# Expert stage: plain row loads issued by ScalarE's queue, residual added by GpSimd

### Which function is being tuned?

```python
x = x + xattn(layernorm(x), ctx, Wq1, Wk1, Wv1, Wk2, Wv2, Wo, bo)   # 8 heads of 64, 512 keys
h = layernorm(x) * gamma + beta
shared = silu(h @ q(shared_w1).T) @ q(shared_w2).T                  # q: ternary weights, row scales
probs = softmax(h @ router_w.T); e = argmax(probs); top = max(probs)
routed = top * (silu(h @ q(expert_w1[e]).T) @ q(expert_w2[e]).T)
out = x + shared + routed
```

### What does the change do?

SP's loop keeps the transposing loads only. ScalarE's queue gets the plain loads (row number read, wait for the ring, issue): two ahead of its loop, then one for tile k+2 at the end of step k. The residual add moves from VectorE to GpSimd, ahead of the store of the same tile. VectorE now waits for a row's plain load and for the add of two tiles ago before it scales a result, and builds the store index of tile k-3 in step k, formerly that of tile k.

```diff
@@ -444,8 +444,6 @@
                 first = sp.value_load(start_i[0:1, a:a + 1], min_val=0, max_val=E * ROOM - P)
                 at_least(sp, e_up_full, a - ERING + 1)
                 sp.dma_start_transpose(e_ht[r], rows[bass.ds(first, P), HROW:REC].bitcast(F16)).then_inc(e_turned[r], 16)
-                at_least(sp, e_out, a - ERING + 1)
-                sp.dma_start(e_rec[r], rows[bass.ds(first, P), 0:HROW]).then_inc(e_loaded[r], 16)
 
         @block.gpsimd
         def _(pool):
@@ -570,6 +568,10 @@
             for a in range(SLOTS):
                 if a == 0:
                     pool.wait_ge(table_ready, 1)
+                pool.wait_ge(e_y, a + 1)
+                if a >= OUTS:
+                    pool.wait_ge(stored[a % OUTS], 16 * (a // OUTS))
+                g.tensor_tensor(e_res[a % OUTS], e_yv[a % 2], e_rec[a % ERING][:, RES:RES + D], ALU.add).then_inc(e_out, 1)
                 pool.wait_ge(e_out, a + 1)
                 pool.wait_ge(e_idx, a + 1)
                 g.indirect_dma_start(out=out, out_offset=bass.IndirectOffsetOnAxis(ap=slot_idx[:, a:a + 1].bitcast(U32), axis=0),
@@ -731,11 +733,25 @@
                 at_least(act, e_down_full, a - 1)
                 a_(e_gh[a % 2], e_gate[a % 2], ACT.Copy, scale=HSCALE).then_inc(e_g_hi, 1)
 
+            def load_row_rest(a):
+                r = a % ERING
+                first = act.value_load(start_i[0:1, a:a + 1], min_val=0, max_val=E * ROOM - P)
+                at_least(act, e_out, a - ERING + 1)
+                act.dma_start(e_rec[r], rows[bass.ds(first, P), 0:HROW]).then_inc(e_loaded[r], 16)
+
+            for i in range(2):
+                act.wait_ge(rows_out[i], 16 * TB * (B // 2))
+            act.wait_ge(pads_out, 16)
+            act.wait_ge(table_ready, 1)
+            for a in range(2):
+                load_row_rest(a)
             for k in range(SLOTS + 1):
                 if k >= 1:
                     tile_gate_hi(k - 1)
                 if k < SLOTS:
                     silu(k)
+                if k + 2 < SLOTS:
+                    load_row_rest(k + 2)
 
         @block.vector
         def _(dve):
@@ -1036,15 +1052,11 @@
 
             def scale_out(a, e):
                 dve.wait_ge(e_down_full, a + 1)
+                dve.wait_ge(e_loaded[a % ERING], 16 * (a // ERING + 1))
+                at_least(dve, e_out, a - 1)
                 v.scalar_tensor_tensor(e_yv[a % 2], OE[a % 2], e_rec[a % ERING][:, META:META + 1],
                                        row_scales[:, bass.ds(e, 1), :].rearrange("p a d -> p (a d)"),
                                        ALU.mult, ALU.mult).then_inc(e_y, 1)
-
-            def add_rest(a):
-                dve.wait_ge(e_y, a + 1)
-                if a >= OUTS:
-                    dve.wait_ge(stored[a % OUTS], 16 * (a // OUTS))
-                v.tensor_tensor(e_res[a % OUTS], e_yv[a % 2], e_rec[a % ERING][:, RES:RES + D], ALU.add).then_inc(e_out, 1)
 
             held = {}
             for k in range(SLOTS + 3):
@@ -1054,9 +1066,8 @@
                     scale_out(k - 3, held[k - 3])
                 if k < SLOTS:
                     gate_up(k, held[k])
-                    index(k)
                 if k >= 3:
-                    add_rest(k - 3)
+                    index(k - 3)
                 if 1 <= k <= SLOTS:
                     gate_low(k - 1)
 
```

### What did one profiled run look like?

The page is one execution under the profiler, slowest core; times in us unless marked ns, Lnnn a source line. Parts: engine busy times, 40 slices in busy tenths (PEclk is TensorE's granted clock), DMA queues, the critical chain, the costliest instruction groups (busy, mean ns, idle before and its releaser), DMA issues.

```text
span 869.3 us, 22036 instructions
## 1 busy us (share of the span) xinstructions
PE 689.0 (79%) x7664; PEld 478.6 (55%) x7664; DVE 692.3 (80%) x1334; ACT 575.4 (66%) x1252; POOL 573.2 (66%) x590
## 2 busy tenths in 40 slices
PE   0688879888989898979888888879897655388874
PEld 0445646555756566656656565656565433266552
DVE  2677978798989899898989898989897732478774
ACT  1488787777878787878787777677876612144442
POOL 2056676969688888879696969596979844133333
PEclk9999998998999898999998989898998765599998
DMA  7179979898998989897979997979898741366652
GB/s 241 43 196 189 185 137 179 141 188 150 178 169 152 182 153 184 152 184 144 185 141 190 145 184 145 178 136 195 149 164 151 140 86 37 77 142 148 148 146 45
DMA packets 390772, 132.08 MB, mean 152 GB/s; under 512 B 364665, under 2 KB 382982, under 8 KB 390664
## 3 DMA queue, kind: packets, MB, share of 16 engines
q1 hardware_dynamic: 386232, 117.96, 74.1%
q0 software_dynamic: 4432, 12.72, 4.7%
HBM read 26.26 MB, written 15.76 MB: 48 GB/s over the span
## 4 chain that ended last, share of the span: by engine, by line
POOL 27%; DVE 20%; PE 17%; issue 10%; DMA 10%; SPq 10%; ACT 5%; DVEq 0%; ACTq 0%; POOLq 0%
POOL p_hl L505 13%; DMA pt<-p_hl 7%; PE FB L308 7%; SPq L446 5%; DVE neg_max L806 4%; POOL g_hl L519 3%; PE S L1145 2%; POOL h L501 2%; POOL h L499 2%; PE O L308 2%; DVE gate L884 2%; SPq L448 2%; SPq L444 2%; POOL o_hl L510 2%; DVE tern L935 2%
## 5 line engine op out<-in xcount | busy, mean ns | idle before, releaser
L505 POOL TENSOR_TENSOR p_hl<-probs,p_hl 128x512 f16<-128x512 f32 x256 | 306.8, 1204 | 129.6 <-ACT p_hl L661 127.6
L654 ACT ACTIVATE probs<-S,neg_max 128x512 f32<-128x512 f32 x256 | 174.4, 681 | 45.9 <-POOL p_hl L505 23.3
L308 PE MATMUL O<-v_hl,pt 128*128 128x64 f16 x3072 | 134.1, 197 | 57.5 <-DMA pt<-p_hl 47.7
L661 ACT ACTIVATE p_hl<-probs 128x512 f16<-128x512 f32 x256 | 159.8, 624 | 21.7 <-DMA pt<-p_hl 21.5
L806 DVE TENSOR_REDUCE neg_max<-S 128x2 f32<-128x1024 f32 x128 | 155.6, 1216 | 20.6 <-PE S L1145 20.2
L308 PEld LDWEIGHTS O<-v_hl,pt 128*128 128x128 f16 x3072 | 123.1, 101 | 83.8 <-DMA pt<-p_hl 36.6
L308 PE MATMUL FB<-xt,w_hl 128*128 128x256 f16 x768 | 116.2, 303 | 18.5 <-DVE v_hl L802 6.2
L1145 PE MATMUL S<-k_hl,q_hl 64*128 64x512 f16 x768 | 113.0, 403 | 2.1 <-DVE v_hl L802 2.0
L308 PEld LDWEIGHTS FB<-xt,w_hl 128*128 128x128 f16 x768 | 75.4, 108 | 53.2 <-issue 15.4
L575 POOL DMA_INDIRECT out<-x_in,slot_idx x39 | 37.9, 971 | 79.1 <-DVE x_in L1047 77.7
L727 ACT ACTIVATE gate<-probs 128x512 f32<-128x512 f32 x39 | 24.6, 631 | 70.3 <-DVE probs L1024 70.3
(11 more groups left out here) (176 smaller groups left out, 1555.4 us busy)
## 6 DMA issues: line engine op xcount, KB each, us to landing
w_raw<-in_L_ffn_expert_w SPq DMA_DIRECT2D x16, 512.0 KB, 4.6
k_hl<-rows SPq DMA_DIRECT2D x39, 132.0 KB, 2.3
x_in<-in_x SPq DMA_DIRECT2D x16, 256.0 KB, 3.0
c_in<-in_ctx SPq DMA_DIRECT2D x16, 256.0 KB, 3.4
pt<-p_hl SPq DMA_TRANSPOSE x256, 3.6
rows<-rec SPq DMA_DIRECT2D x1, 2080.0 KB, 10.9
w_raw<-in_L_ffn_shared_w SPq DMA_DIRECT2D x2, 512.0 KB, 6.4
k_hl<-rows SPq DMA_TRANSPOSE x39, 3.0
```

What stands on the lines that cost most here:

```text
L308: last = nc.tensor.matmul(o, l, r, start=(start and n == 0), stop=(n == len(terms_) - 1))
L505: g.tensor_tensor(p_hl[u % 4][:, 1, :], probs[u % 3][:, :], p_hl[u % 4][:, 0, :], ALU.subtract)\
L654: a_(probs[u % 3][:, :], S2[u // 2 % 2][:, u % 2, :], ACT.Exp, bias=neg_max[:, u // 2 % 4, u % 2:u % 2 + 1], accum_out=sums[:, u % 32:u % ...
L661: a_(p_hl[u % 4][:, 0, :], probs[u % 3][:, :], ACT.Copy).then_inc(p_hi_ready, 1)
```

### What were the times without the change?

| what | value |
| --- | --- |
| time, median of 3 runs | 868.78 us (867.46 to 872.02) |
| the profiled execution: its time, span | 870.99 us, 869.3 us |
| first transposing row load begins, last indirect store begins | 748.35 us, 860.79 us |
| SP, one transposing load, one plain load (typical, expert stage) | 1.21 us, 0.44 us |
| VectorE, residual add (L1047), mean of 39 | 419 ns |
| GpSimd, indirect store (L575), mean of 39 | 971 ns |
| 780 to 800 us: busy TensorE, VectorE, ScalarE, GpSimd | 16.31, 16.19, 9.83, 6.80 us |
| 780 to 800 us: granted TensorE clock, DMA share | 1.00, 0.62 |

### What did the forecast say?

TensorE was to bound the expert stage once SP was freed: 38 steps times (2.66 - 2.35) gives 11.8 us off, the tail 1.5 to 2 us back, net about 10. Predicted 859.5 us, range 854 to 869.

### Faster or slower?

The kernel now needs 1.3% more time.

The kernel became slower: 881.53 us median (879.51 to 884.68), against 870.4 for the kernel before in the same comparison; ratio 1.0134, 95% interval 1.0086 to 1.0182. The forecast was 859.5 us with a range of 854 to 869.

The account below looks back on a forecast made before the run.

Parts of the forecast that it names:

- SP's queue had set the pace: Expert stage: SP's transposing loads follow one another at 2.66 us a tile; no arithmetic engine needs that long.
- 2.35 had been forecast: Expert stage after the change: us per tile, TensorE's 2.31 with a little loss, against 2.66 before, over 38 steps.
- 1.9 had been forecast: SP's queue without plain loads: repeats after about 1.9 us, running ahead until the ring of six is full.
- ScalarE has room for the loads: ScalarE per tile: two passes of 0.63 us plus a load issue partly under the Silu, about 2.0 us, below 2.31.
- The forecast's strongest way to a slower kernel: ScalarE's issue does not overlap its passes: period 1.26 + 1.2 to 1.4 us, kernel about 872; slower by over 0.5%: 0.12.
- together 2.1 to 2.2 us. Both fit, GpSimd barely: GpSimd per tile: stores repeating at 1.46 us plus an add of about 0.6, below TensorE's 2.31; ScalarE fits too.
- the tail: Last stores at the end: each 0.6 us later for the add; two or three tiles give 1.5 to 2 us back.

### Why was the prediction wrong?

**The main cause.** The added residual made GpSimd the engine that paces the expert stage. An add, the wait for it and a store took GpSimd 2.55 us a tile undisturbed, and 3.07 where the add ran beside VectorE's split of the gate, which read two tiles in SBUF; 23 of 39 adds took about 1.25 instead of 0.74 us. Each add started within 0.03 us of the end of the store ahead of it, so GpSimd never stood idle between two tiles: 38 times 2.55 is 96.9 us, the long adds hold 11.7 more and two long stores 0.9, and from the first to the last store it took 109.9 us, against 97.4 before. With one of the split's two inputs moved to PSUM, the only edit, all 39 adds took at most 0.753 us and the kernel 868.92 instead of 881.53 us. The difference of 12.6 us is close to the 11.7 of the long adds.

**Right: SP's queue had set the pace, and taking the plain loads off it frees it.** With the load move alone the kernel took 858.44 us against 870.7, TensorE held 88% of the chain in the steady stretch, and a tile took 2.40 us instead of 2.66; 2.35 had been forecast. In the changed kernel SP started its first seven transposing loads (758.52 - 746.77) / 6 = 1.96 us apart, five of the six steps 1.88 to 1.93; 1.9 had been forecast.

**Right: ScalarE has room for the loads.** With the loads moved and the add left on VectorE, the issue put 0.53 us between its two passes, which had been 0.04, and both were done before VectorE's next tile was there. The forecast's strongest way to a slower kernel was that ScalarE would not fit. The kernel did become slower, but by another engine: with the loads on ScalarE and the add on VectorE it was 1.5% faster.

**The step that failed: "together 2.1 to 2.2 us. Both fit, GpSimd barely".** This was the forecast's sum of an add and a store on GpSimd, held against TensorE's pace. It was mis-sized twice, even without any collision. The add was put at 0.6 us, half of a pass over 512 columns; it took 0.75. And a store that follows its own add starts 0.80 us after the add's end, where stores alone had 0.49 between them (the kernel before, at its end: 859.38 - 857.92 - 0.97): it waits for an add that was issued just before it, and that hand-over was not in the sum. 0.75 + 0.80 + 0.99 is 2.55, above the 2.40 that TensorE needs and hardly below SP's old 2.66. So the gain of the loads was spent even in the kernel without long adds, against the load move alone: 35 steps times (2.57 - 2.40) is 6 us, and the last three stores came some 1.1 us later each (2.56 instead of 1.45 apart), 3 us more; 868.92 - 858.44 = 10.5 was measured. With the add of the next tile put ahead of the store as well, the gap fell to 0.16, GpSimd waited for VectorE again, and the kernel took 861.78 us. Of the 22.0 us between the forecast of 859.5 and the measured 881.53, this step, with the tail, accounts for about 9.4 (868.92 - 859.5) and the collision below for 12.6.

**What was not in the forecast at all: the two engines hold each other up.** The sum gave GpSimd's add one length and no term for what VectorE does beside it. VectorE's split, started together with the add, lengthened it by 0.51 us. That happened once early and then in 22 tiles in a row. GpSimd was by then the slower one: in 24 tiles VectorE's scaling waited for an add, 22.1 us in all, since there are two result buffers, and so its split came to the same place of each tile, on top of the next add. With one of the split's inputs in PSUM the two still started together in 16 tiles, and the add took 0.74 or 0.75 us in each. The Trainium skill, "SBUF — State Buffer", section "Who interferes with whom", says that a VectorE instruction with two SBUF inputs contends with a GpSimd instruction that reads SBUF, and one with at most one SBUF input outside the two-port modes doesn't; the runs agree with both halves, an add of 1.25 us beside the split with two SBUF inputs and of 0.75 beside the split with one.

**The tail**, the last stores coming one after another, was foreseen, but too small: 0.6 us more for each late store, where 1.1 was measured (2.56 instead of 1.45 apart).

**Open:** that the two result buffers kept the collision in place is read from the waits; no kernel with a third was run. Why GpSimd's add gave way when both started together, and by 0.51 us, isn't shown either.

### What carries over to other kernels?

Before work is moved to an engine that looks idle (here GpSimd, 6.80 of 20 us busy), add up its repeat time in program order: every pass, the hand-over between a pass and the instruction that waits for it, and the issue of its DMAs, and hold it against the pace that the other part of the change is to reach, not against the old one. A pass on GpSimd has no fixed length beside VectorE: look for VectorE passes with two SBUF operands in the same stretch, and if there is PSUM to spare, put one of these operands there. A wait for a pass issued just before can be avoided by issuing the next tile's pass in between; here that took the gap from 0.80 to 0.16 us. And time the halves of a change apart: the load move alone took 858.44 us, and no kernel with the add on GpSimd was faster, 861.78 at best.

### What did the runs show that was not expected?

- VectorE's split of 0.68 us that started together with an add lengthened the add by 0.51 us (1.25 against 0.74), and was not lengthened itself. Moving one of the split's two inputs to PSUM removed this altogether.
- It goes the other way round as well: VectorE's index pass over 128x1, 0.15 us elsewhere, took 0.64 where GpSimd's store was under way, and ended 0.10 us after it (798.91 against 798.81).
- GpSimd's indirect store was held up too. In the kernel after it took 1.43 instead of 0.99 us where a split from SBUF began 0.12 us before it (VectorE and GpSimd, timeline at 776 us):

```profile
775.81 0.69 DVE L1045 SCALAR_TENSOR_TENSOR p_hl<-gate,p_hl 128x512 f16<-128x512 f32 x1
...
775.93 1.43 POOL L577 DMA_INDIRECT out<-x_in,slot_idx  x1 [0.80 <-DVE slot_idx L1050]
```

In the same kernel three stores where such a split began 0.11 to 0.26 us after them kept 0.99 us, so the order matters; with one input of the split in PSUM a store stayed at 1.00 us even where the split began 0.13 us before it. The Trainium skill, "SBUF — State Buffer", section "Who interferes with whom", reports that a `tensor_tensor` did not stall GpSimd's DMAs and infers as the reason that descriptor generation needs the write interface of the shared ports, while that pass takes the read interface alone. The store above, 0.44 us longer beside a pass with two SBUF inputs, differs from that, and the measurement decides here.

- GpSimd's add over 256 columns took 0.75 us where its subtract over 512, with a float16 result, took 1.20 in the kernel before: an estimate from the two, as if the type of the result made no difference, gives 0.30 us for any pass and 0.45 for each 256 columns, so half the columns are not half the time.
